# A perceiver block: the retention queries are multiplied in the retention phase, and the third residual's rows are kept in DRAM

## What was changed

The attention phase no longer multiplies the retention queries and no longer copies them. It keeps the turned normalised rows of all groups in `xn2T` (the place of `ret_q`), and the retention phase multiplies them, chunk by chunk, into two pairs of PSUM banks. VectorE multiplies the product by `s_rows` straight from PSUM and adds it to `x_all` in place; the scaling on GpSimd is gone. The stages of a chunk stand a step apart: a step holds the multiplication of chunk i+1 on TensorE, the scaling of chunk i, the statistics of chunk i-1 and the normalising and turning of chunk i-2. `x3` is no longer turned: `acc` starts as the turned normalised rows alone, copied by ScalarE (`start_sum`), `x3` is written to DRAM (4 MB) during the retention phase, read back into `xnT` once the experts have taken their last columns from it, and added by VectorE in the finish phase, where ScalarE no longer takes half of the copies.

```diff
                 if back:
                     wait_for(pe, pvT_ready, b + 1)
-                    wait_for(pe, r_copied, a)
+                    wait_for(pe, x2_ready, b)
                     for dc in range(DC):
...
                     wait_for(pe, pvT_ready, b + 1 if back else NG)
+                    if not back:
+                        wait_for(pe, xn2T_ready, a)
...
-                if last_one:
-                    wait_for(pe, xn2T_ready, a + 1)
-                    wait_for(pe, x2_ready, b + 1 if back else NG)
-                    for dc in range(DC):
-                        last = pe.matmul(psR, xn2T[odd][:, dc, :], a_wq[:, dc, :], start=(dc == 0), stop=(dc == DC - 1))
-                    last.then_inc(r_done, 1)
                 if front:
                     wait_for(pe, xnT_ready, f + 1)
                     for ec in range(DC):
...
                 if last_one:
                     wait_for(act, xn2_turned, a + 1)
-                    wait_for(act, r_done, a - 1)
-                    copy(xn2T[odd][:, :, :], psT).then_inc(xn2T_ready, 1)
+                    copy(m.xn2T[:, ds(a * D, D)].rearrange("p (c n) -> p c n", c=DC), psT).then_inc(xn2T_ready, 1)
                 if front:
                     context_copy(f, even, 2)
                     context_copy(f, even, 3)
-                if last_one:
-                    wait_for(act, r_done, a + 1)
-                    copy(ret_q[:, ds(a * D, D)], psR).then_inc(r_copied, 1)
                 if front:
                     wait_for(act, q_done, f + 1)
                     wait_for(act, s_done, f - 1)
...
+def start_sum(act, m, chunk):
+
+    n = 4 * GCOLS
+    act.activation(m.acc[:, :, ds(chunk * 4 * P, 4 * P)].rearrange("p c (b t) -> p c b t", t=T),
+                   m.xnT[:, ds(chunk * n, n)].rearrange("p (b c k) -> p c b k", c=DC, k=KT)[:, :, :, 0:T], ACT.Copy)
...
+    ps_r = [psum[0:2], psum[2:4]]
+    ps_xnT = psum[4:8]
+    psU, psUT = psum[4][0:T, 0:D], psum[5]
+    psM, psRows = psum[6], psum[7]
...
             def step(i, r):
-                if is_in(i, 0, NCH - 1):
-                    qs = ret_q[:, ds(i * W, W)].rearrange("p (g d) -> p g d", d=D)
-                    pool.tensor_tensor(qs, qs, s_rows[:, :].unsqueeze(1).to_broadcast([P, C, D]), ALU.mult) \
-                        .then_inc(s["q_scaled"], 1)
                 if is_in(i, 1, NCH):
-                    j, rj = i - 1, 1 - r
-                    wait_for(pool, s["nmr_done"], i - 2)
+                    j = 1 - r
                     wait_for(pool, s["xn_done"], C * (i - 2))
                     wait_for(pool, s["rstd_done"], i - 1)
                     wait_alone(pool, s["ag_done"], i, m.pool_seen)
-                    pool.tensor_scalar(veps[:, :], bn2[rj][:, :, 1], EPS, None, ALU.add).then_inc(s["veps_done"], 1)
+                    pool.tensor_scalar(veps[:, :], bn2[j][:, :, 1], EPS, None, ALU.add).then_inc(s["veps_done"], 1)
                     wait_for(pool, s["veps_done"], i)
-                    pool.tensor_tensor(rstd[rj][:, :], veps[:, :], half4[:, :], ALU.pow).then_inc(s["rstd_done"], 1)
+                    pool.tensor_tensor(rstd[j][:, :], veps[:, :], half4[:, :], ALU.pow).then_inc(s["rstd_done"], 1)
 
             two_deep(pool, NCH, 1, step)
+
+        @block.sync
+        def _(sp):
+            with sp.Fori(0, NCH) as i:
+                sp.wait_ge(s["x3_done"], i + 1)
+                sp.dma_start(x_rows[:, ds(i * W, W)], x_all[:, ds(i * W, W)]).then_inc(s["x3_stored"], 16)
+            sp.wait_ge(s["x3_stored"], 16 * NCH)
 
         @block.vector
         def _(dve):
@@ -642,103 +638,115 @@
             dve.wait_ge(s["rows_done"], 1)
             dve.tensor_copy(s_rows[:, :].rearrange("p (t c q) -> p q c t", c=DC, q=GB),
                             psRows[:, 0:D].rearrange("p (q c t) -> p q c t", q=GB, c=DC)).then_inc(s["rows_copied"], 1)
+            dve.wait_ge(s["rows_copied"], 1)
 
             def step(i, r):
                 if is_in(i, 0, NCH - 1):
-                    wait_for(dve, s["q_scaled"], i + 1)
-                    wait_for(dve, s["x3_turned"], 2 * (i - 1))
-                    wait_for(dve, s["xn_done"], C * (i - 1))
-                    dve.tensor_tensor(x3[r][:, :], x_all[:, ds(i * W, W)], ret_q[:, ds(i * W, W)], ALU.add).then_inc(s["x3_done"], 1)
-                    wait_for(dve, s["nmr_done"], i - 1)
+                    wait_for(dve, s["x3_done"], i - 1)
+                    for h in range(2):
+                        wait_for(dve, s["q_done"], 2 * i + h + 1)
+                        dve.tensor_tensor(prod[r][:, h * 2 * D:(h + 1) * 2 * D].rearrange("p (g d) -> p g d", d=D),
+                                          ps_r[r][h][:, :].rearrange("p (g d) -> p g d", d=D),
+                                          s_rows[:, :].unsqueeze(1).to_broadcast([P, 2, D]), ALU.mult) \
+                            .then_inc(s["q_scaled"], 1)
+                    wait_alone(dve, s["q_scaled"], 2 * i + 2, m.seen)
+                    xs = x_all[:, ds(i * W, W)]
+                    dve.tensor_tensor(xs, xs, prod[r][:, :], ALU.add).then_inc(s["x3_done"], 1)
+                if is_in(i, 2, NCH + 1):
                     wait_for(dve, s["rstd_done"], i - 1)
-                    wait_alone(dve, s["x3_done"], i + 1, m.seen)
-                    for g in range(C):
-                        last = dve.bn_stats(bn6[r][:, g, :], x3[r][:, g * D:(g + 1) * D])
-                    last.then_inc(s["st_done"], 1)
-                    wait_alone(dve, s["st_done"], i + 1, m.seen)
-                    for g in range(C):
-                        last = dve.bn_aggr(bn2[r][:, g, :], bn6[r][:, g, :])
-                    last.then_inc(s["ag_done"], 1)
-                if is_in(i, 2, NCH + 1):
-                    for h in range(2):
-                        g0 = (i - 2) * C + 2 * h
-                        wait_for(dve, s["x3_turned"], 2 * (i - 2) + h + 1)
-                        wait_for(dve, s["xn_copied"], g0 + 2)
-                        for c in range(DC):
-                            last = dve.tensor_tensor(m.acc[:, c, ds(g0 * P, 2 * P)], ps_x3T[h][:, c * 2 * P:(c + 1) * 2 * P],
-                                                     tokens(xnT[:, ds(g0 * GCOLS, 2 * GCOLS)])[:, c, :, :, :], ALU.add)
-                        last.then_inc(s["acc_done"], 1)
-                if is_in(i, 0, NCH - 1):
-                    wait_for(dve, s["xn_done"], C * (i - 1))
-                    wait_for(dve, s["ag_done"], i + 1)
-                    wait_for(dve, s["rstd_done"], i + 1)
+                    wait_for(dve, s["xn_done"], C * (i - 3))
                     dve.scalar_tensor_tensor(out=nmr[r][:, :], in0=bn2[r][:, :, 0], scalar=-1.0, in1=rstd[r][:, :],
                                              op0=ALU.mult, op1=ALU.mult).then_inc(s["nmr_done"], 1)
+                if is_in(i, 1, NCH):
+                    j = 1 - r
+                    wait_for(dve, s["ag_done"], i - 2)
+                    wait_alone(dve, s["x3_done"], i, m.seen)
+                    for g in range(C):
+                        last = dve.bn_stats(bn6[j][:, g, :], x_all[:, ds((i - 1) * W + g * D, D)])
+                    last.then_inc(s["st_done"], 1)
+                    wait_for(dve, s["nmr_done"], i - 2)
+                    wait_alone(dve, s["st_done"], i, m.seen)
+                    for g in range(C):
+                        last = dve.bn_aggr(bn2[j][:, g, :], bn6[j][:, g, :])
+                    last.then_inc(s["ag_done"], 1)
 
             two_deep(dve, NCH, 2, step)
 
         @block.tensor
         def _(pe):
+            def queries(i, r, groups):
+                for g in groups:
+                    if g % 2 == 0:
+                        wait_for(pe, s["q_scaled"], 2 * (i - 2) + g // 2 + 1)
+                    for dc in range(DC):
+                        last = pe.matmul(ps_r[r][g // 2][:, g % 2 * D:(g % 2 + 1) * D],
+                                         m.xn2T[:, ds((i * C + g) * D + dc * P, P)], m.a_wq[:, dc, :],
+                                         start=(dc == 0), stop=(dc == DC - 1))
+                    if g % 2 == 1:
+                        last.then_inc(s["q_done"], 1)
+
             pe.matmul(psU, m.time_mask[:, :], m.u_rows[:, :], start=True, stop=True).then_inc(s["u_summed"], 1)
+            pe.wait_ge(m.xn2T_ready, NG)
+            queries(0, 0, range(0, 1))
             pe.wait_ge(s["u_copied"], 1)
             for dc in range(DC):
-                last = turn(pe, psT[0][:, dc * T:(dc + 1) * T], u[:, dc * P:(dc + 1) * P], ident[0:T, 0:T])
+                last = turn(pe, psUT[:, dc * T:(dc + 1) * T], u[:, dc * P:(dc + 1) * P], ident[0:T, 0:T])
             last.then_inc(s["u_turned"], 1)
+            queries(0, 0, range(1, 2))
             pe.wait_ge(s["uT_copied"], 1)
             for ec in range(DC):
                 for dc in range(DC):
                     last = pe.matmul(psM[:, ec * T:(ec + 1) * T], m.a_wk[:, dc, ec * P:(ec + 1) * P], uT[:, dc, :],
```

(128 more changed lines are left out.)

## What the kernel has to compute

```python
def xattn(x, ctx, Wq, Wkv):          # scores over 257 keys, softmax, values
    k, v = split(ctx @ Wkv, 2)
    return softmax((x @ Wq) @ k.T / 16) @ v

def retention(x, Wq, Wk, Wv):        # x is normalised
    Q, K, V = x @ Wq, x @ Wk, x @ Wv
    m = einsum('btd,bt->td', K, V.sum(-1))       # over the whole batch
    S = scan(s -> 0.96875 * s + m[t], over t)    # reordered to (T, D)
    return S[None] * Q

def ffn(x, W1, b1, W2, b2, Wa, Wb):  # top 3 of 8 experts, picked for each batch
    w = top3_weights(softmax(tanh(x.mean(1) @ W1 + b1) @ W2 + b2))
    return x + sum_e w[:, e] * (gelu(x @ Wa[e]) @ Wb[e])

x = x + xattn(layernorm(x), ctx, ...)
x = x + retention(layernorm(x), ...)
x = x + ffn(layernorm(x), ...)       # adds its normalised input and the experts' sum
```

## Where the time went without the edit

| | us |
|---|---|
| median of three runs | 1032.05 |
| profiled execution, its own time | 1031.78 |
| its span in the trace | 1030.1 |
| TensorE busy in the span | 934.6 (91%) |
| VectorE busy | 602.5 (58%) |
| ScalarE busy | 583.4 (57%) |
| attention phase, from start to about | 279 |
| retention phase, up to the router's first instruction | 279 to 354.1 |
| TensorE busy from 290 to 355, at a granted clock of 0.74 | 34.49 of 65 |
| VectorE busy from 290 to 355 | 50.59 of 65 |
| one VectorE copy of a 128x512 tile from PSUM (L1213) | 0.69 |
| four normalisations of 128x256 on ScalarE (L734) | 2.08 |

### Its profile

How to read it: one execution, slowest core, us unless ns; L and a number is a source line. 1 busy time by engine, 2 the same in 40 slices (tenths; PEclk the granted TensorE clock), 3 DMA queues, 4 the chain that set the end, 5 groups by cost and what they waited for, 6 DMA issues and landing times. The chain is left out here.

```text
span 1030.1 us, 19324 instructions
## 1 busy us (share of the span) xinstructions
PE 934.6 (91%) x5764; PEld 772.6 (75%) x5764; DVE 602.5 (58%) x1152; ACT 583.4 (57%) x1109; POOL 292.8 (28%) x663
## 2 busy tenths in 40 slices
PE   6899999999726517999999999999999999999995
PEld 5687787787525516888888888888888888899995
DVE  1466666666468635555555555555555555578772
ACT  3465665665324407556666556666555666677772
POOL 3122222222245100222332222233222233254440
PEclk9899999999867758999999999999999999999998
DMA  8754554452000016543333443333443334346734
GB/s 280 233 173 141 148 173 139 152 167 96 2 0 1 1 25 194 157 138 103 110 109 109 146 140 102 106 109 110 127 151 113 103 110 125 114 143 212 223 110 163
DMA packets 138020, 130.35 MB, mean 127 GB/s; under 512 B 66946, under 2 KB 113154, under 8 KB 137986
## 3 DMA queue, kind: packets, MB, share of 16 engines
q1 hardware_dynamic: 137986, 129.93, 40.5%
HBM read 110.82 MB, written 4.19 MB: 112 GB/s over the span
## 5 line engine op out<-in xcount | busy, mean ns | idle before, releaser
L1126 POOL TENSOR_TENSOR acc<-acc,z 128x64 f32 x440 | 192.4, 474 | 473.0 <-DVE z L1097 473.0
L1105 DVE TENSOR_TENSOR h_lo<-bank,h_hi 128x512 fp32r<-128x512 f32 (+1 forms) x256 | 157.5, 615 | 236.9 <-ACT bank L1070 236.5
L1069 ACT ACTIVATE h_hi<-bank 128x512 fp32r<-128x512 f32 (+1 forms) x256 | 137.6, 537 | 219.0 <-PE bank L1142 219.0
L1142 PE MATMUL bank<-x_hi,wa_hi 128*128 128x512 f32 (+1 forms) x512 | 186.6, 364 | 21.3 <-DVE wa_lo L1089 21.3
L1142 PE MATMUL bank<-x_lo,wa_hi 128*128 128x512 f32 (+1 forms) x512 | 186.3, 364 | 0.0
L1142 PE MATMUL bank<-x_hi,wa_lo 128*128 128x512 f32 (+1 forms) x512 | 186.2, 364 | 0.0
L1155 PE MATMUL pair<-h_hi,wb_hi 128*128 128x512 f32 (+1 forms) x512 | 144.2, 363 | 0.0
L1155 PE MATMUL pair<-h_hi,wb_lo 128*128 128x512 f32 (+1 forms) x512 | 144.2, 363 | 0.0
L1159 PE MATMUL pair<-h_lo,wb_hi 128*128 128x512 f32 (+1 forms) x512 | 144.1, 363 | 0.0
L1070 ACT ACTIVATE bank<-bank 128x512 f32<-128x512 f32 (+1 forms) x256 | 137.0, 535 | 0.0
L1142 PEld LDWEIGHTS bank<-x_hi,wa_hi 128*128 128x128 f32 x512 | 96.8, 189 | 38.2 <-issue 21.8
(11 more groups left out here) (208 smaller groups left out, 1148.7 us busy)
## 6 DMA issues: line engine op xcount, KB each, us to landing
acc<-in_ctx_dram SPq DMA_DIRECT2D x32, 1024.0 KB
raw_a<-in_L_ffn_Wa_dram SPq DMA_DIRECT2D x64, 512.0 KB, 4.0
raw_b<-in_L_ffn_Wb_dram SPq DMA_DIRECT2D x64, 512.0 KB, 5.7
cols<-xnT SPq DMA_DIRECT2D x440, 33.0 KB, 1.8
x_all<-in_x_dram SPq DMA_DIRECT2D x8, 512.0 KB, 6.8
xnT<-in_ctx_dram SPq DMA_DIRECT2D x32, 128.0 KB
out_dram<-res SPq DMA_DIRECT2D x8, 512.0 KB, 4.6
x_wkv<-in_L_xattn_Wkv_dram SPq DMA_DIRECT2D x1, 512.0 KB, 4.0
```

The lines of the kernel that those rows point to most:

```text
L1069: act.activation(h_s[fc % 4][HI][:, 0:sizes[1] * T], bank, ACT.Gelu_apprx_tanh).then_inc(h_hi[fc], 1)
L1105: dve.tensor_tensor(lo, psH[fc % 4][:, 0:w], hi.bitcast(F32), ALU.subtract).then_inc(h_lo[fc], 1)
L1126: last = pool.tensor_tensor(a, a, z[q][:, :, j * T:(j + 1) * T], ALU.add)
L1142: last = pe.matmul(psH[fc % 4][:, 0:w], wa_s[r][a][:, dc, fc * P:(fc + 1) * P], x_s[r][b][:, dc, 0:w], start=(n == 0), stop=(n == 5))
```

## Timing with the edit

Change in run time: -3.9%.

The changed kernel takes 992.96 us (median of 4 runs, 990.64 to 995.06) against 1032.17 us before: a ratio of 0.9612, 95% interval 0.9579 to 0.9645, or 39 us less. The profiled execution was the fastest of the four, 990.64 us with a span of 989.0 us, so the two traces differ by 41.1 us. `nmr` is the 128x4 instruction of VectorE that prepares the bias of the normalisation for one chunk of 4 groups; it comes once a chunk and so marks the steps of the retention phase. Cut at the same instructions, they differ as follows (differences worked out from the starts of the instructions named).

A forecast was written before the change was run, and what follows sets the result against it. The prediction took TensorE to bound attention (7.70 us a step), VectorE to set the retention chunk (7.29 us) and stores to bound the finish. Its sum, 1032 - 23 - 2 - 11 + 3 + 0.5, gave 999 us, range 989 to 1011.

The forecast's parts named there:

- Attention, forecast 25 us less: Attention phase: TensorE's step falls from 7.70 to about 6.85 us over 27 of 32 steps, 23 us, plus 2 us at its end.
- the last product and its copy: End of the attention phase: the last query multiplication and its copy stand alone; removing them saves 2 us more.
- The rival: Attention phase: a chain through ScalarE and VectorE holds the step at 7.70 us; part of the slower case, chance 0.03.
- Retention, forecast 11 - 3 = 8 us less: Retention phase: eight shorter chunks save about 11 us; deeper pipeline, prologue queries and first `acc` copies give back about 3.
- The forecast's 5.3 us for TensorE: Retention chunk on TensorE: 16 matmul pieces costing 4 x 0.87 us plus about 1.8 us of turning, at full clock.
- VectorE's 5.1 to 5.5 us: Retention step on VectorE: two PSUM products, the 1.21 us addition, 1.41 us statistics and about 1 us small work and waits.
- The 3 us to be given back: Retention phase: deeper pipeline, queries in the prologue and first copies of `acc` cost about 3 us.
- The slower side: Attention stays at 7.70 us and half-clocked TensorE needs 2 x 5.3 us a retention chunk: 1058 us; slower has chance 0.03.
- The rows through DRAM, forecast 0 to +1 us: Before the finish: reading 4 MB back falls where transfers are idle and should end before the finish; 0 to +1 us.
- bound by its stores: Finish phase: its stores stay the limit; counted with the read-back at 0 to +1 us.

## Looking back

### Why the prediction was right, and what was off in it

**Main cause.** The kernel became 39 us faster (1032.17 to 992.96 us) for two reasons. TensorE, which bounds the attention phase, does one product less per group: 26.0 us in the traces, and 23 us came back when the product alone was put back at its old place. And the retention phase lost 17.3 us (75.0 to 57.7 us), mostly because GpSimd's scaling no longer stands in VectorE's way: the old kernel without that scaling alone took about 15 us less (14.7 by the medians, 16 by the ratio), and the changed kernel with an equal multiplication on GpSimd took 13 us more (12 by the ratios). The forecast of 999 us was 6 us too high. In the traces attention gave 1.0 us more than forecast, the retention phase 9.3 us more, and the later phases took 2.3 us more instead of 0.5.

**Attention, forecast 25 us less, traced 26.0.** The forecast took the spacing of 0.87 us between the product and the next work on TensorE, called the step bound by TensorE, and counted 27 steps, 23 us, and 2 us for the last product and its copy. The step went from 7.70 to about 6.84 us; 28 steps gave 24.3 us and the end of the phase 1.4. TensorE is busy 100.00 of 100 us in a window of the phase, before and after. The rival, that a chain through ScalarE and VectorE would hold the step at 7.70 us, did not occur: with the product put back on TensorE and ScalarE's copy still left out the step was again 7.69 us, so the copy of 0.38 us had no price. VectorE went from 50.82 to 57.23 us busy of the 80 us from 70 to 150, so it is not the limit.

**Retention, forecast 11 - 3 = 8 us less, traced 17.3 less.** The forecast took VectorE as the engine that sets a chunk and saw that the scaling stretched it; that was right, and both terms were mis-sized. The forecast itself held the numbers for more: a chunk of 7.29 us before and 5.1 to 5.5 after are about 2 us apart, 16 us over eight chunks, yet the sum entered 11. The changed steps in fact run at 4.5 to 4.7 us as long as TensorE is a chunk ahead, then twice at 5.25 us, bound by TensorE at full clock (records of 3.62 us for the queries and 1.96 us for the turning, which overlap), and at 3.6 to 3.8 us when no query product is left. The forecast's 5.3 us for TensorE was right and held for two steps only; VectorE's 5.1 to 5.5 us was too high. From the first chunk's `nmr` (VectorE's small 128x4 instruction, one a chunk) to the eighth's the phase lost 18.2 us. The 3 us to be given back, for a longer pipeline, the queries in the prologue and the copies of `acc`, were 0.9 us: the start went from 18.6 to 18.8 us and the end from 6.5 to 7.2. What the forecast missed there is that the old start paid for the scaling too. VectorE waited 2.52 us for the first scaled queries, and its first addition then took 3.35 us instead of 1.21, beside the second scaling; without the scaling that start is 4.8 us shorter. The changed kernel spends this on its own longer start.

**The small instruction.** The forecast noted the 2.21 us of `nmr` "beside GpSimd's scaling" and priced it as one term of VectorE's step. It is no cost of the instruction but an exclusion. While GpSimd multiplies for about 2.3 us, `nmr` and the 1024-wide addition, which both have two inputs in SBUF, are held: with the multiplication put into the changed kernel, `nmr` ended at 283.96 us and the multiplication at 283.94. Whichever comes second waits, `nmr` in most steps, the addition in one (3.20 instead of 1.23 us), GpSimd itself where the addition was under way. The Trainium skill, page "SBUF — State Buffer", section "SBUF: two separate sides", states that the port pair which the two engines share is an exclusive lock: of a VectorE instruction with two SBUF inputs and a GpSimd instruction that reads SBUF, the one that starts first has it for the whole instruction, and the other fully blocks. The traces agree, with 2.20 to 2.32 us for `nmr` against 0.16. The product from PSUM has only one input in SBUF; two of them took 1.29 us beside the multiplication and 1.25 to 1.29 us without it.

**Staging.** With scaling, statistics and `nmr` of one chunk in one step again, VectorE waits 1.6 to 1.8 us a step for GpSimd's root, and the changed kernel took 7 us more by the ratios and 9 by the medians (its retention phase, in a single trace, 14.6 us more). Before the change the addition of the turned tensors, 1.42 us, partly filled this gap, so part of what staging gives only replaces that filling.

**The slower side.** The forecast set 2 x 5.3 us a retention step against the case that TensorE runs at half clock there, and gave this side 3 in 100. The granted clock was 1.00 from the first to the eighth `nmr`, with TensorE busy 26.98 of 31.68 us. Nor is the higher clock what made the phase faster: before, single steps at a granted clock of 0.50, 0.59 and 1.00 took 7.29, 7.08 and 7.32 us.

**The rows through DRAM, forecast 0 to +1 us.** The transfers back end before 963 us and the finish starts its turning at 971.47 us. The finish went from 16.9 to 17.5 us in single traces. The forecast left it bound by its stores, and this did not hold, at a price of no more than these 0.6 us: before, the copies waited 2.6 us (VectorE) and 2.4 us (ScalarE) for stores, and now VectorE, with 16 additions of 0.69 us and nothing on ScalarE, waits for no store. What the round trip costs by itself was not measured with a run of its own; the later phases together scatter by 3 us from execution to execution, more than the effect.

What remains open is the rest of the retention gain. The phase takes 60.8 us in the old kernel without scaling and 57.7 in the changed one. These 3 us are a balance: the query products and their two multiplications from PSUM came in, the staging and the third residual that is no longer turned gave time back. Of these only the staging was measured alone, and no run separates the third residual.

### What to carry to other kernels

Work on the engine that bounds one phase can be moved into a phase where that engine idles, at the price of what the second phase has to wait for; look at the spacing of starts on the bounding engine, not at the listed lengths (0.87 against 1.03 us here). Where a tiny instruction of VectorE is listed with the length of a GpSimd instruction running beside it (2.21 against 0.16 us here), count it as waiting: take the GpSimd work away from that stretch, or give VectorE an operand in PSUM. And multiply out a per-step difference before it goes into the sum; here 2 us over eight chunks stood in it as 11 us instead of 16.

### What the runs showed of the hardware that was not expected

- The profile counts VectorE's blocked time as busy: 42.29 us with GpSimd's scaling and 30.38 without it, for the same 95 instructions. The block works both ways: GpSimd's multiplication of 2.36 us is listed with 3.24 us when VectorE's addition is under way at its issue.
- The end of the retention phase varies with the execution. The same code after the eighth `nmr` took 7.17 us at a granted clock of 0.79, 10.28 us at 0.67 (product put back) and 10.21 us at 0.60 (GpSimd multiplying): longer where the clock was lower. Single traces of this phase are therefore good to about 3 us, and the medians are the better evidence.
- In the old retention phase the length of a step did not follow TensorE's clock: 7.08 to 7.32 us at granted clocks from 0.50 to 1.00.
- Transfers at 371 GB/s over 6 us and 281 GB/s over 10 us left the expert phase's TensorE without a gap.
